# Attention: products of zeros where TensorE has less than 1.75 filler matmuls a slot

## The edit

```diff
+STEADY = 1.75
...
             e.wait_ge(sINA, N_INA)
+            e.wait_ge(vI, 1)
...
-                spare, hold = 0.0, 0
+                spare, hold, owed = 0.0, 0, 0.0
                 for r in range(64):
...
                     for size in SLOTS[r % 2]:
                         if n >= 2:
                             e.wait_ge(aE, n - 1)
+                        while owed >= 1.0:
+                            e.matmul(PS[:, (n % 2) * 4, :], IDB[:], ZERO[:], start=True, stop=True)
+                            owed -= 1.0
                         for i in range(size):
...
                         mm.then_inc(pSCR, 1)
                         n += 1
                         spare = min(spare + SPARE[size], SPARE[size] + 1.0)
-                        begun = False
+                        begun, used = False, 0
                         while spare > 0 and r >= hold:
                             cost = next(fill, 0)
...
                             else:
                                 spare -= cost
+                                used += cost
                                 begun = True
+                        owed = min(max(owed + STEADY * size / 3.0 - used, -1.0), 2.5)
```

## The computation

```python
x = x + attn(layernorm(x)) ; x = x + ffn(layernorm(x))      # x: 2 x 8192 x 1024 fp32

def attn(X):                       # "heads" attend within one token group
    Q = X @ W_q + b_q; K = X @ W_k + b_k; V = X @ W_v + b_v
    Q = (Q * scale).reshape(n, 16, l, 64); K = (K * scale).reshape(n, 16, l, 64)
    V = V.reshape(n, 16, l, 64)
    A = softmax(einsum('neax,nebx->neab', Q, K), axis=2)      # over a
    return (diagonal(A)[..., None] * V).reshape(n, l, 1024) @ W_o + b_o

def ffn(x):                        # 8 experts, each token takes the best one
    e = argmax(x @ Wr.T + br)
    return (relu(x @ W1[e].T + b1[e]) @ W2[e].T + b2[e])
```

## The kernel as it stood

| | |
|---|---|
| time, median of 3 runs | 2636.46 us (2636.14 to 2741.13) |
| profiled execution, its time | 2636.67 us |
| its span, slowest core | 2634.9 us |
| PE busy | 2112.7 us (80%), 9896 matmuls |
| ACT busy | 2042.1 us (78%) |
| score matmuls (L461) | 4096, 1094.0 us, 446.0 us idle before them |
| granted clock, mean of each core | 0.753 to 0.759 |
| granted clock 660 to 1260 us / 1860 to 2110 us | 0.71 / 0.56 |

### Profiler output for the unedited kernel

How to read it: one execution, slowest core, us unless ns; L and a number is a source line. 1 busy time by engine, 2 the same in 40 slices (tenths; PEclk the granted TensorE clock), 3 DMA queues, 4 the chain that set the end, 5 groups by cost and what they waited for, 6 DMA issues and landing times. The chain is left out here.

```text
span 2634.9 us, 24767 instructions; the slowest of 8 cores (2628.0 to 2634.9 us)
## 1 busy us (share of the span) xinstructions
PE 2112.7 (80%) x9896; PEld 708.9 (27%) x9904; DVE 552.4 (21%) x1265; ACT 2042.1 (78%) x2709; POOL 149.3 (6%) x202
## 2 busy tenths in 40 slices
PE   5878787877777878778787877777777599999997
PEld 2212111211111212111111221111111256666664
DVE  5322122222121212121112221110110211222221
ACT  2999999999999999999999999999999311111110
POOL 0000000000000000000010000000000101111101
PEclk9787676768676766776676768655555699999999
DMA  9999999999999999999940000040000279999985
GB/s 197 130 112 119 117 121 125 123 121 119 118 122 123 120 121 121 119 122 116 122 58 12 9 12 9 13 140 0 13 8 4 66 263 285 301 313 291 295 283 140
DMA packets 38846, 329.47 MB, mean 125 GB/s; under 512 B 8721, under 2 KB 9553, under 8 KB 26432
## 3 DMA queue, kind: packets, MB, share of 16 engines
q0 software_dynamic: 16000, 156.41, 50.2%
q1 hardware_dynamic: 22000, 171.30, 19.8%
q10 hardware_dynamic: 720, 0.08, 0.0%
HBM read 449.05 MB, written 157.63 MB: 230 GB/s over the span
## 5 line engine op out<-in xcount | busy, mean ns | idle before, releaser
L461 PE MATMUL PS<-AR 64*128 64x512 bf16 x4096 | 1094.0, 519 | 446.0 <-ACT EA L593 235.8
L593 ACT ACTIVATE EA<-PS 128x1536 bf16<-128x1536 f32 x580 | 978.5, 1687 | 13.6 <-PE PS L461 12.6
L593 ACT ACTIVATE EB<-PS 128x1536 bf16<-128x1536 f32 x580 | 878.3, 1514 | 21.0 <-PE PS L461 20.6
L461 PEld LDWEIGHTS PS<-AR 64*128 64x128 bf16 x4096 | 156.0, 101 | 1151.8 <-ACT EA L593 511.7
L641 ACT ACTIVATE AR<-PS,B1C 128x320 bf16<-128x320 f32 x128 | 67.6, 528 | 455.4 <-PE PS L546 454.2
L290 PE MATMUL PS<-XLT,WR 128*128 128x512 bf16 x768 | 291.9, 468 | 2.5 <-DVE XLT L703 0.9
L523 PE MATMUL PS<-WR,AR 128*128 128x512 bf16 (+1 forms) x1248 | 231.6, 380 | 4.7 <-issue 4.7
L546 PE MATMUL PS<-AR,WR 128*128 128x0 bf16 x1600 | 177.8, 274 | 0.5 <-DVE AR L887 0.5
L546 PEld LDWEIGHTS PS<-AR,WR 128*128 128x128 bf16 x1600 | 156.8, 98 | 21.3 <-issue 2.1
L593 ACT ACTIVATION_READ_ACCUMULATOR EA<-PS 128x1 f32 x580 | 158.1, 273 | 0.0
L593 ACT ACTIVATION_READ_ACCUMULATOR EB<-PS 128x1 f32 x580 | 157.2, 271 | 0.0
(11 more groups left out here) (116 smaller groups left out, 1091.6 us busy)
## 6 DMA issues: line engine op xcount, KB each, us to landing
w1b<-w1t POOLq DMA_DIRECT2D x64, 1024.0 KB, 19.5
w2b<-w2t POOLq DMA_DIRECT2D x64, 1024.0 KB
WR<-w2b SPq DMA_DIRECT2D x26, 2048.0 KB, 13.0
WR<-w1b SPq DMA_DIRECT2D x25, 2048.0 KB, 13.8
XA<-w1b SPq DMA_DIRECT2D x7, 2048.0 KB, 11.6
XA<-w2b SPq DMA_DIRECT2D x6, 2048.0 KB, 15.1
XA<-x SPq DMA_DIRECT2D x16, 512.0 KB, 53.7
XR<-x SPq DMA_DIRECT2D x16, 512.0 KB, 59.0
```

The source lines that it names most:

```text
L461: mm = e.matmul(PS[:, (n % 2) * 4 + i, :], kb[w % 2][hp:hp + 64, gb // 2, t0 * P:(t0 + 1) * P], QB[w % 2][hp:hp + 64, ga // 2, :], start=T ...
L593: e.activation(EO[n % 2][:, 0:size * 512], scores, AF.Exp, accum_out=ZC[:, w % 2, r, i:i + 1]).then_inc(aE, 1)
```

## A guess before measuring

The prediction took ScalarE's exponentials to bound attention, with 36.6 us idle behind TensorE's scores; taking off a little over half gave 2636 - 21 = 2615 us, 8 times in 10 between 2600 and 2639 us.

## Measured

New time over old: 1.0149, so slower.

The changed kernel takes 2674.97 and 2677.14 us, against 2636.14 to 2637.9 us before: a ratio of 1.0149, 95% interval [1.0119, 1.0178]. The profiled execution took 2677.14 us with a span of 2675.3 us. The spans of the cores, which lay between 2628.0 and 2634.9 us, now lie between 2653.2 and 2675.3 us; their mean went from 2631.3 to 2663.7 us, so some 8 of the 40 us of the slowest core are a wider spread.

The account below looks back on a forecast made before the run.

Parts of the forecast that it names:

- The first: Attention's bare slots: 1.87 zero products on average give about 20 matmuls in 6 us, the density that held 2.4 GHz.
- The second: ScalarE's waits for TensorE's scores in attention: a little over half of 36.6 us comes back, 2636 - 21 = 2615 us.
- 36.6 us of waits: ScalarE's whole idle time behind TensorE's scores in attention, 20.6 + 12.6 + 3.4 us, 1.4% of 2636 us.
- The aside: Attention: filler that begins at the low level, or loses the clock in a short pause, pays some 3 us until it returns.
- The third step: Outside the recovered waits nothing is added; falls behind fp32 transposes, router and diagonal stay, and zeros at high level delay nobody.
- strongest way to the other side: Clock keeps falling: filled slots last near 1.9 us for 1.5, a third of 1280 add 170 us, 2807 us.
- the slower side beyond 2%: Whole kernel: chance 0.05 of being slower by over 2%, against 0.90 within 2% and 0.05 faster.

## Afterwards

### Why the prediction was wrong

The prediction was 2615 us, a gain of 21 us, from three steps.

The first, that products of zeros in bare slots keep the clock up, was right: a stretch with 13 matmuls in 6 us at 1.2 GHz had 20 at 2.4 GHz after the change, stretches of zeros alone kept 2.4 GHz, and the slots at 1.2 GHz fell from 769 to 262 a core. The Trainium skill, "TensorE: Matmul & The Clock Gate", section "What's actually happening", says that the low level is the resting state and activity releases it; the trace agrees, and shows that products of zeros count as activity.

The second, that a little over half of 36.6 us of waits would come back, was right in kind and small in size: slots now at full clock without zeros lost 37.8 us before and lose 6.1, a gain of 31.7 us. Nor were the 36.6 us all that could be got back, as the prediction had it. Their sum leaves out a fourth row of 2.1 us, and by start-to-start times the exponentials lost 74.6 us before, for idle rows begin at the end of a record and records of ScalarE stretch (1.59 us where starts are 1.42 apart). The aside that a stretch of filler caught at the low clock pays some 3 us does not come out either: at 1.2 GHz 59.5 falls a core lost 67.7 us together, 1.1 us each.

The third step failed: "Nothing is added elsewhere". It had seen that the clock would still fall behind the fp32 transposes, the router and the diagonal, and took those falls as staying what they were. They do stay (59.5 falls a core before, 53.6 after). But before the change many ran out into bare scores, where TensorE has 1.03 us of work for 1.43 us of exponential and the low clock is free. Afterwards the zeros stand there: two of them, 0.97 us, and the scores, 0.96 us, make a slot of 1.93 us. This is the main cause: 109 slots a core had zero products at 1.2 GHz and took 39.0 us longer than the same slots before, some 98 of which had been at 1.2 GHz already. With two or more zeros they last 2.02 us, of which TensorE is busy for 1.93. Slots at 1.2 GHz without zeros added 14.2 us, zeros at full clock 9.6 us, where the prediction had written nothing; -31.7 + 39.0 + 14.2 + 9.6 makes the 31 us that attention lost on a mean core, and a wider spread of the cores brings the slowest to 40. The prediction did name filled slots at 1.2 GHz as its strongest way to the other side, priced them at 170 us for a third of the slots, and gave the slower side beyond 2% a chance of 0.05; 109 slots instead of a third of 1280 were enough to turn the sign, and the falls that this needed were in the trace already.

The runs bear that out. With the zero products only 64 columns wide the clock is that of before, and slots with zeros at 1.2 GHz lose 0.026 us each instead of 0.31 to 0.40 (the kernel took 2651.26 to 2655.84 us). With small pieces of filler booked by their width, so that zeros stand beside them as well (302 more), the falls drop to 29.0 a core, the slots at 1.2 GHz to 95, and the attention stage of a mean core loses 5.8 us instead of 31.2 (the kernel took 2641.64 to 2671.38 us, still 0.75% more than before). With one product a slot instead of 1.75 the clock does not hold, 359 slots with one zero product at 1.2 GHz lose 69.0 us, and the kernel takes 2702.91 and 2704.21 us. The rival, that zeros between the wait and the scores delay these, is small in the change: with 532 of 997 moved ahead of the wait attention lost 29.7 us, with all of them moved (871 are left) 52.4 us. In the kernel with one product a slot it is larger: moved ahead of the wait, 406 products cost 48.8 us where 429 had cost 65.3. These moves also changed how often the clock fell (69 and 93 times a core), so they bound the place only roughly.

Not settled: why narrow zeros still cost 13.9 us in attention, how much of the 9.6 us at full clock is the place of the zeros, and what it is that each fall of the clock depends on.

### What to carry to other kernels

Filler that is to hold a clock has to be priced at the low clock, for the slots where the clock falls in spite of it: count those falls in the trace first, and take away their causes before filling the gaps. The smaller dose was the worse one here: with one product a slot the cost stood in 359 slots a core, with 1.75 in 109. With two buffers compare slot by slot, not by means: the room of a long slot does not pass to the short ones.

### What the runs showed of the hardware

TensorE's granted clock stays low without any long idle stretch. Before the change it was at 1.2 GHz for up to 112.6 us on end while scores came in every slot (13 matmuls in 6 us), and TensorE was never idle for more than 1.26 us there. With one product a slot 732 of 1279 slots were at 1.2 GHz, with 1.75 a slot 262.

A TensorE that the profile shows as busy can sit at the low clock. At 1889.2 us the clock fell behind fp32 transposes, and it stayed at 1.2 GHz for 17 us, through 6.00 us with the router's products of 8 columns (busy 6.00) and 6.30 us with 20 matmuls, mostly scores and zeros (busy 6.14). The falls stand mostly at the same places in both kernels: 358 of the 429 on 8 cores lie within five slots of a fall before. Of the falls before, 315 of 470 came within 5 us behind fp32 transposes or products of 2 or 8 columns, which holds for only 30% of the attention stage; with zeros put beside those pieces the falls went from 53.6 to 29.0 a core. The Trainium skill, "TensorE: Matmul & The Clock Gate", section "A second HAM failure mode: psum-queue depth-cycling", tells of a clock that oscillates on short idles between groups of matmuls. The 53.6 falls a core here are such an oscillation, but no run here shows that short idles are what makes it.

Products of an identity with a tile of zeros kept 2.4 GHz in stretches of the attention stage on 8 cores at once (0.93 to 0.94 from 1700 to 1860 us on every core, where the kernel before had 0.57 to 0.60), as the matmuls of the experts did (0.98 to 0.99).
